# Positional bands of an attention block in blocks of 32 queries and 108 columns in place of 64 and 140

**Profile.** How to read it: one execution, slowest core, us unless ns; L and a number is a source line. 1 busy time by engine, 2 the same in 40 slices (tenths; PEclk the granted TensorE clock), 3 DMA queues, 4 the chain that set the end, 5 groups by cost and what they waited for, 6 DMA issues and landing times.

```text
span 396.8 us, 8362 instructions
## 1 busy us (share of the span) xinstructions
PE 364.3 (92%) x3010; PEld 273.7 (69%) x3018; DVE 248.7 (63%) x742; ACT 252.1 (64%) x511; POOL 139.1 (35%) x138
## 2 busy tenths in 40 slices
PE   9989699879999999998998668989999999999996
PEld 8687445434766455666775457868877988898795
DVE  1587521776434775887998957768754774454244
ACT  1434467446754759584797389879988677664620
POOL 0090000055421758375576866516340040121000
PEclk9989999999999999999999969999999999999999
DMA  7904456998299769758960500000000000000000
GB/s 255 391 14 138 119 223 224 247 233 272 88 217 240 206 154 231 200 172 183 180 123 0 211 2 1 2 0 2 0 2 28 0 2 0 28 2 0 29 0 28
DMA packets 57708, 44.12 MB, mean 111 GB/s; under 512 B 36180, under 2 KB 46812, under 8 KB 57411
## 3 DMA queue, kind: packets, MB, share of 16 engines
q1 hardware_dynamic: 50968, 38.98, 38.4%
q10 hardware_dynamic: 6699, 4.60, 3.8%
HBM read 21.65 MB, written 21.92 MB: 110 GB/s over the span
## 4 chain that ended last, share of the span: by engine, by line
PE 76%; DVE 12%; issue 4%; ACT 3%; POOL 2%; DMA 2%; DVEq 0%; SPq 0%; ACTq 0%; POOLq 0%
PE ps L1170 15%; PE ps L984 8%; PE ps L1010 7%; PE ps L1048 6%; PE ps L1153 4%; PE ps L968 4%; PE ps L963 4%; PE ps L1155 3%; PE ps L1154 3%; PE ps L1032 3%; PE ps L923 2%; PE ps L916 2%; DMA RP<-in_ew 2%; PE ps L1012 2%; PE ps L1074 1%
## 5 line engine op out<-in xcount | busy, mean ns | idle before, releaser
L432 POOL TENSOR_TENSOR RS<-RS,mx 128x1232 f32<-128x1232 f32 x16 | 35.9, 2249 | 86.3 <-DVE mx L768 86.3
L1170 PEld LDWEIGHTS ps<-RE,RP 128*128 128x128 f32 x512 | 60.0, 192 | 3.1 <-issue 1.3
L1170 PE MATMUL ps<-RE,RP 128*128 128x128 f32 x512 | 61.5, 276 | 0.4 <-DVE x L889 0.3
L668 ACT ACTIVATE RP<-ps,RL 128x512 f32<-128x512 f32 x64 | 43.8, 687 | 23.1 <-PE ps L1155 22.4
L889 DVE SCALAR_TENSOR_TENSOR x<-ps,RL,x 128x128 f32<-128x128 f32 x128 | 36.0, 344 | 31.7 <-PE ps L1170 30.4
L1010 PE MATMUL ps<-keysA,qT 128*128 128x512 f32 (+1 forms) x96 | 43.2, 531 | 4.2 <-DVE RS L762 2.8
L984 PEld LDWEIGHTS ps<-RP 64*64 64x64 f32 x1024 | 29.2, 132 | 25.7 <-issue 20.9
L984 PE MATMUL ps<-RP 64*64 64x140 f32 x1024 | 41.4, 288 | 2.8 <-DVE RP L754 1.5
L436 POOL TENSOR_TENSOR RS<-RS,fac 128x1232 f32<-128x1232 f32 x16 | 36.0, 2250 | 19.5 <-DVE fac L778 18.3
L1048 PE MATMUL ps<-outV,RT 128*128 128x128 f32 (+1 forms) x320 | 39.6, 280 | 0.3 <-DVE x L822 0.3
L1048 PEld LDWEIGHTS ps<-outV,RT 128*128 128x128 f32 (+1 forms) x320 | 37.8, 194 | 2.7 <-issue 2.3
(11 more groups left out here) (152 smaller groups left out, 698.9 us busy)
## 6 DMA issues: line engine op xcount, KB each, us to landing
skew_scratch<-RP SPq DMA_DIRECT2D x64, 280.0 KB, 3.1
RS<-skew_scratch SPq DMA_DIRECT2D x32, 308.0 KB, 5.8
vo_scratch<-RW ACTq DMA_DIRECT2D x1, 2464.0 KB
outV<-vo_scratch SPq DMA_DIRECT2D x4, 576.0 KB, 6.6
x<-in_x SPq DMA_DIRECT2D x4, 256.0 KB, 9.0
RE<-in_ew SPq DMA_DIRECT2D x1, 1024.0 KB, 4.9
RP<-in_ew SPq DMA_DIRECT2D x1, 1024.0 KB, 7.0
out<-x SPq DMA_DIRECT2D x4, 256.0 KB, 2.3
```

The source lines that it names most:

```text
L432: nc.gpsimd.tensor_tensor(s_heads(t), s_heads(t), wide(mx, t), ALU.subtract).then_inc(sm_sub, 1)
L668: nc.scalar.activation(ehT[:, k, :], ps[:, e1_bank(g, k), :], ACT.Silu, bias=eb1[:, k:k + 1]).then_inc(eh_done, 1)
L1170: last = nc.tensor.matmul(ps[:, e2_bank(g, e), D * k:D * k + D], ehT[:, 2 * e + i, P * k:P * k + P], ew2[:, 2 * e + i, :], start=(i == 0), ...
```

**Starting point.**

- time, median of 3 runs: 400.65 us (397.01 to 400.97)
- the profiled execution: time, span: 398.56 us, 396.8 us
- PE busy: 364.3 us (92%)
- ScalarE (ACT), VectorE (DVE), GpSimd (POOL) busy: 252.1, 248.7, 139.1 us
- matmuls of the bands (L984): 1024 records, 41.4 us busy, first at 48.0, last at 175.3 us
- copies of the bands, 128x280: ScalarE 64 of 392 ns, VectorE 32 of 447 ns
- store of the bands to scratch: 64 of 280 KB
- chain that ended last: PE 76%, DVE 12%, issue 4%, ACT 3%, POOL 2%, DMA 2%

**Reference program.**

```python
rpos = jnp.arange(Lq - 1, -Lk, -1).astype(jnp.float32)
head_r = (_pos_emb(rpos) @ Wr).reshape(-1, D_V, N_HEADS)
hq = (q @ Wq).reshape(Bq, Lq, D_K, N_HEADS)
hk = (k @ Wk).reshape(Bq, Lk, D_K, N_HEADS)
attn = jnp.einsum('bidn,bjdn->bijn', hq, hk)
idx = Lq - 1 - jnp.arange(Lq)[:, None] + jnp.arange(Lk)[None, :]
b_full = jnp.einsum('bidn,jdn->bijn', hq, head_r)
attn = attn + jnp.take_along_axis(b_full, idx[None, :, :, None], axis=2)
attn = attn + jnp.einsum('bjdn,d->bjn', hk, ub_w)[:, None, :, :]
attn = attn + jnp.einsum('jdn,d->jn', head_r, vb_w)[idx][None]
attn = softmax(attn / jnp.sqrt(D_MODEL), axis=2)
```

**Modification.** ROWS falls from 64 to 32, so WIN falls from 140 to 108, and a unit has four blocks of queries in place of two: 16 f32 matmuls of 108 columns on array tiles of 64 rows and 32 columns (eight such tiles) in place of 8 matmuls of 140 columns on 64x64 tiles (four). A copy from PSUM has 216 columns in place of 280, a store 216 KB in place of 280, and the shifted read of a tile is four transfers in place of two. The ring has nine slots in place of seven. ORDER is another list of the same steps; two stretches of it are shown, its start and that around the last `c` step.

```diff
-ROWS = P // 2
+ROWS = P // 4
 WIN = ROWS + J - 1
...
-BR = 7
+BR = 9
...
 ORDER = """
-hb0 ha0 bd0 bd1 bd2 hb1 ha1 bd3 ms0 bd4 hb2 bd5 ha2 bd6 bd7 bd8 ha3 bd9
+ha0 hb0 ha1 bd0 bd1 bd2 hb1 bd3 ha2 bd4 bd5 bd6 hb2 bd7 ha3 bd8 bd9 hb3
...
-pv9 c14 fd3 pu10 gs0 pt11 fi1 mx14 pu11 pv10 xb2 fx1 gx0 c15 mx15 nm12 nm13 fq1 ex14 gn0 sp0 ex15 gh0 pv11 vi3 pt12
+c14 mx14 gx0 c15 pu9 ex14 gn0 mx15 nm10 sp0 pv8 ex15 fi1 gh0 nm11 fx1 pv9 nm12 pt10 go0 rs0 pu10 fq1 pt11 nm13 pu11 fg4 pv10
...
 """
...
-                    for h in range(2):
+                    for h in range(P // ROWS):
                         src = skew[t][ROWS * h:ROWS * h + ROWS]
...
-                    dve.wait_ge(pos_in[t % SLOTS], 2 * 16 * (t // SLOTS + 1))
+                    dve.wait_ge(pos_in[t % SLOTS], P // ROWS * 16 * (t // SLOTS + 1))
...
-                        for h in range(2):
+                        for h in range(P // ROWS):
                             first = L - P * m - ROWS * (h + 1)
                             for side in range(2):
                                 half = halfrows(side)
-                                last = nc.tensor.matmul(ps[halfrows(h), band_bank(u, side), WIN * i:WIN * i + WIN],
+                                last = nc.tensor.matmul(ps[ROWS * h:ROWS * h + ROWS, band_bank(u, side), WIN * i:WIN * i + WIN],
```

More of the change, by code:

```diff
@@ L68 @@
 ORDER = """
-hb0 ha0 bd0 bd1 bd2 hb1 ha1 bd3 ms0 bd4 hb2 bd5 ha2 bd6 bd7 bd8 ha3 bd9 hb3 bd10 bd11 hb4 bd12 bd13 ha4 bd14 rd0 bd15 bd16 rd1 hb5 ha5 bd17 bd18 qw0 rd2 bd19 hb6 bd20 rd3 c0 vi0 vi1 ha6 bd21 mx0 ex0 bd22 bd23 c1 mx1 bd24 nm0 ex1 c2 bd25 hb7 bd26 pt0 pu0 mx2 bd27 ha7 nm1 ex2 c3 pt1 mx3 hb8 nm2 ha8 ex3 bd28 pv0 pu1 bd29 bd30 pt2 bd31 pv1 rd4 pu2 bd32 nm3 bd33 rd5 hb9 bd34 ha9 bd35 pv2 pt3 pu3 bd36 bd37 hb10 rd6 c4 ha10 bd38 bd39 mx4 pv3 rd7 ex4 c5 ya0 bd40 xb0 bd41 nm4 hb11 bd42 ha11 bd43 mx5 bd44 yx0 bd45 c6 ex5 bd46 nm5 rd8 ha12 pt4 hb12 yn0 mx6 bd47 c7 bd48 rd9 pu4 bd49 pt5 hb13 mx7 fs0 ha13 bd50 ex6 bd51 rd10 ha14 bd52 pu5 hb14 nm6 fn0 bd53 ex7 c8 fi0 bd54 mx8 pv4 bd55 fx0 bd56 rd11 c9 bd57 mx9 nm7 bd58 ha15 ex8 hb15 ex9 bd59 c10 bd60 mx10 nm8 bd61 nm9 pt6 bd62 bd63 pu6 ex10 pv5 fq0 c11 nm10 fg0 rd12 pt7 pv6 pu7 fh0 mx11 fg1 pt8 ft0 pv7 vi2 pu8 ya1 fg2 rd13 fh1 pt9 fh2 xb1 fd0 rd14 ft1 c12 mx12 fg3 pv8 yx1 pu9 ex11 c13 fd1 ft2 yn1 rd15 fh3 pt10 fs1 fd2 ex12 mx13 ft3 fn1 nm11 ex13 pv9 c14 fd3 pu10 gs0 pt11 fi1 mx14 pu11 pv10 xb2 fx1 gx0 c15 mx15 nm12 nm13 fq1 ex14 gn0 sp0 ex15 gh0 pv11 vi3 pt12 ya2 nm14 pu12 go0 fg4 rs0 pt13 pu13 yx2 pv12 yn2 fh4 fg5 ft4 pv13 fs2 rx0 fh5 fg6 rn0 pt14 fd4 pu14 nm15 ft5 fg7 fn2 pv14 fh6 rh0 m0.0 pt15 fi2 m0.1 fd5 pu15 ft6 fx2 xb3 rl0 m0.2 pv15 fq2 fh7 m0.3 rw0 fd6 ya3 fg8 m0.4 rb0 ft7 n0.0 yx3 fg9 m0.5 fh8 sp1 fd7 gs1 m0.6 ft8 n0.1 fh9 m0.7 fg10 ft9 m0.8 n0.2 gx1 yn3 fh10 fd8 m0.9 gn1 fs3 fg11 fd9 m0.10 gh1 m0.11 n0.3 ft10 fh11 go1 m0.12 rs1 n0.4 fn3 fi3 ft11 fd10 m0.13 n0.5 fd11 fx3 m0.14 gs2 rx1 n0.6 fq3 m0.15 rn1 n0.7 gx2 rh1 m1.0 m1.1 rl1 m1.2 m1.3 gn2 m1.4 m1.5 rw1 m1.6 m1.7 fg12 rb1 gh2 m1.8 n1.0 fg13 fh12 n1.1 m1.9 m1.10 n1.2 fh13 go2 rs2 m1.11 m1.12 ft12 fg14 m1.13 ft13 fd12 fh14 rx2 n1.3 n1.4 fg15 m1.14 fd13 rn2 n1.5 rh2 m1.15 fh15 m2.0 rl2 ft14 n1.6 m2.1 m2.2 fd14 ft15 m2.3 m2.4 rw2 m2.5 fd15 m2.6 m2.7 gs3 n1.7 m2.8 gx3 m2.9 rb2 n2.0 gn3 m2.10 m2.11 gh3 n2.1 m2.12 go3 rs3 n2.2 m2.13 m2.14 n2.3 rx3 n2.4 m2.15 rn3 n2.5 n2.6 m3.0 rh3 m3.1 m3.2 rl3 m3.3 n2.7 m3.4 m3.5 m3.6 m3.7 rw3 m3.8 m3.9 rb3 m3.10 m3.11 n3.0 m3.12 m3.13 n3.1 m3.14 m3.15 n3.2 n3.3 n3.4 n3.5 n3.6 n3.7
@@ new lines @@
+ha0 hb0 ha1 bd0 bd1 bd2 hb1 bd3 ha2 bd4 bd5 bd6 hb2 bd7 ha3 bd8 bd9 hb3 bd10 bd11 bd12 ha4 bd13 hb4 bd14 rd0 bd15 bd16 ha5 bd17 rd1 hb5 bd18 bd19 rd2 ha6 ms0 bd20 bd21 bd22 rd3 qw0 hb6 bd23 ha7 bd24 bd25 hb7 c0 bd26 bd27 bd28 hb8 bd29 mx0 bd30 ha8 ex0 c1 rd4 bd31 c2 bd32 nm0 vi0 vi1 bd33 bd34 mx1 ha9 hb9 bd35 rd5 ha10 ex1 c3 bd36 bd37 pt0 mx2 hb10 mx3 nm1 bd38 bd39 ex2 ha11 c4 bd40 pu0 rd6 bd41 pt1 nm2 mx4 hb11 ex3 bd42 bd43 nm3 pu1 ex4 rd7 pv0 bd44 nm4 pt2 ha12 pv1 rd8 c5 hb12 mx5 bd45 pu2 bd46 pt3 ex5 bd47 pu3 pv2 xb0 c6 pv3 ya0 bd48 pt4 bd49 rd9 yx0 mx6 bd50 nm5 ha13 bd51 rd10 c7 mx7 ex6 hb13 c8 bd52 pu4 yn0 bd53 ha14 pt5 nm6 fs0 ex7 bd54 mx8 rd11 hb14 bd55 fn0 c9 bd56 mx9 ha15 bd57 fi0 bd58 hb15 bd59 nm7 ex8 pu5 bd60 ex9 bd61 fx0 c10 bd62 mx10 nm8 bd63 pv4 fq0 ex10 c11 nm9 fg0 pt6 rd12 pv5 pu6 fg1 pt7 fh0 pv6 pu7 rd13 ft0 mx11 fg2 pv7 vi2 ya1 fh1 ft1 fg3 xb1 fh2 pt8 fd0 ft2 yx1 c12 fh3 yn1 rd14 mx12 rd15 ex11 fd1 c13 fs1 pu8 fd2 ft3 pt9 ex12 fn1 mx13 fd3 gs0 ex13 c14 mx14 gx0 c15 pu9 ex14 gn0 mx15 nm10 sp0 pv8 ex15 fi1 gh0 nm11 fx1 pv9 nm12 pt10 go0 rs0 pu10 fq1 pt11 nm13 pu11 fg4 pv10 rx0 fg5 pt12 fh4 rn0 fh5 pv11 vi3 ft4 ya2 nm14 pu12 fg6 rh0 m0.0 fd4 yx2 pt13 xb2 m0.1 rl0 ft5 fh6 pv12 m0.2 pu13 yn2 rw0 fs2 m0.3 pt14 rb0 m0.4 nm15 ft6 fd5 fg7 n0.0 fn2 m0.5 pv13 fi2 fh7 sp1 ft7 pu14 m0.6 fd6 fx2 pt15 fd7 gs1 m0.7 pv14 fq2 xb3 gx1 n0.1 fg8 m0.8 gn1 pu15 m0.9 fg9 gh1 m0.10 pv15 fh8 fh9 ya3 n0.2 m0.11 yx3 go1 rs1 ft8 n0.3 yn3 fg10 m0.12 ft9 fd8 fh10 n0.4 m0.13 rx1 fd9 fs3 ft10 m0.14 n0.5 fg11 rn1 m0.15 fn3 n0.6 fi3 fh11 fd10 rh1 n0.7 fx3 ft11 m1.0 rl1 m1.1 fd11 m1.2 fq3 m1.3 m1.4 rw1 m1.5 gs2 fg12 m1.6 m1.7 gx2 rb1 n1.0 m1.8 fg13 gn2 fh12 n1.1 m1.9 gh2 n1.2 m1.10 go2 ft12 rs2 fh13 m1.11 fg14 n1.3 ft13 m1.12 m1.13 rx2 fd12 n1.4 m1.14 m1.15 rn2 fd13 fg15 n1.5 rh2 fh14 m2.0 m2.1 fh15 rl2 n1.6 ft14 m2.2 m2.3 fd14 ft15 m2.4 m2.5 rw2 fd15 m2.6 gs3 m2.7 n1.7 m2.8 gx3 rb2 n2.0 m2.9 gn3 m2.10 m2.11 gh3 n2.1 m2.12 go3 m2.13 rs3 n2.2 m2.14 rx3 n2.3 n2.4 m2.15 rn3 n2.5 rh3 m3.0 m3.1 rl3 m3.2 n2.6 m3.3 m3.4 n2.7 m3.5 m3.6 m3.7 m3.8 rw3 m3.9 m3.10 rb3 n3.0 m3.11 n3.1 n3.2 m3.12 m3.13 n3.3 n3.4 m3.14 m3.15 n3.5 n3.6 n3.7
```

**Estimate beforehand.** The prediction took PE to bound the kernel. It summed 5 us from the bands and 3 to 4 us from the wait for the expert weights to 8 to 9 us off 400.65: 392.5 us, range 385.5 to 401.5.

**Effect.** Run time went down by 3.6%.

After the change the kernel takes 384.88 us (median of 4 runs, 382.34 to 386.29), against 399.56 us for the kernel before beside it: ratio 0.9639, 95% interval 0.9594 to 0.9684, 14.7 us less. The profiled execution took 385.06 us, its span is 383.3 us, 13.5 us under that of before.

A forecast was written before the change was run, and what follows sets the result against it.

The forecast's parts named there:

- PE bounds the kernel: Whole kernel: PE sets the time, and the matmuls of the bands are a part of its chain.
- Eight array tiles stream side by side: Bands: eight tiles stream together in place of four, two units take 0.89 us in place of 1.11; 5 us counted.
- The way to the other side: Bands: only four tiles stream or issue separates them, 17 us more, 414 us in all; slower by over 1% 0.14.
- The wait for the expert weights: After the last content step: the load starts earlier with PE work beside it; 3 to 4 of 6.67 us idle recovered.
- The step that failed: New list: last content step moves ahead of value products of tiles 8 to 10 and two tiles' transposes; 3 to 4 us.
- Shorter copies and smaller stores are off the chain: Copies of the bands: ScalarE and VectorE some 8 us less together, mostly off the chain, as is the smaller store.

**Why the prediction was wrong: right way, a sum that was too small.**

The prediction forecast 392.5 us, 8 to 9 us less, with a range down to 385.5; measured were 384.88 us, 14.7 us less. The main cause of what it missed: the new list of steps closes idle time of PE (TensorE, the matmul engine) around the bands, the matmuls of the positional term, and it does so fully only with nine slots of the ring in place of seven. In the two profiles PE's idle time ahead of the load of the expert weights falls by 6.1 us, and the sum had no term for it. Most of that lies between 40 and 100 us: PE idles there for 8.64 us before, 6.05 with the new list alone, 6.35 with the new list, the blocks of 32 and seven slots, and 4.40 with nine slots as well.

- **PE bounds the kernel: right.** It is busy for 92% of the span before and 94% after. Of the 13.5 us between the two spans 4.7 are busy time and 8.8 idle time of PE.
- **Eight array tiles stream side by side: right; the size was a little off.** 18 to 24 matmul records are open at a time in place of 8 to 12. The prediction took 0.89 us for two units in place of 1.11, 0.22 less, or 7 us over the 32 pairs, and counted 5. Two whole units measured 1.05 us in place of 1.18, 0.13 us a pair, or 4.2 us over 32 pairs; busy time of the bands fell by 4.0 us, from 41.4 to 37.4. With the new order and seven slots in both, going to the blocks of 32 took the ratio from 0.9818 to 0.9728, 3.6 us of 400, the same size, though the intervals are about 0.005 wide to either side. With the old order the blocks and the nine slots gave 5.5 us. The way to the other side that the prediction named, only four tiles at a time and 17 us more, did not come.
- **The wait for the expert weights: right, but not by itself.** 3 to 4 us were counted as recovered, because the new list starts the load earlier and leaves PE work to do beside it; idle time in the 30 us from the load's start fell from 8.45 to 5.41 us. The load starts 19.7 us earlier, but that is no gain by itself: more work is left behind it. With the blocks and the ring as after the change, and the new list only up to the value product of tile 7 (`pv7`), the kernel had a ratio of 0.9722; the rest of the list brings it to 0.9639, 3.3 us of 400. With the old list up to there and the new one behind, it took 396.31 us, ratio 0.9949, no better than the 394.8 us, 0.9862, of the blocks and the ring alone, although PE's idle time at the load was as short (5.63 us).
- **The step that failed: the order was read at one place alone.** The sum took from the new list only the stretch around the last content step, and put the rest of the list at nothing without a reason. With the new list alone, old blocks and seven slots, the kernel took 392.31 us, ratio 0.9818. With the new list only up to the value product of tile 7, and blocks and ring as after the change, it took 388.36 us, 0.9722, against 0.9862 for blocks and ring with the old list throughout: 5.6 us by the front of the list, while the wait at the load stayed at 8.24 us. Which of the moves in the front does it was not tried singly; the lines that vanish from PE's waits are those of the content matmuls (3.3 us), of the first transposes and of one copy of the queries (0.8 us each). With the new list alone and seven slots the same lines are gone but for one: a content matmul still waits 1.8 us for VectorE to empty a bank, where it was 1.9 before.
- **The ring: left out of the sum.** With the whole change but seven slots the kernel took 389.22 us, 0.9728 (0.9677 to 0.9779) against 0.9639 (0.9594 to 0.9684) with nine, 3.6 us, and ScalarE and VectorE waited 7.0 and 6.5 us for stores to leave their slots, of which nothing is seen with nine. The kernel before has no wait of a copy for a store with seven slots: the new order makes it, the further slots take it away. With it a content matmul waits 1.7 us for VectorE, which the store held up. Of the 4.5 us by which the profile with seven slots is longer, 2.5 are idle time of PE and 2.0 busy time, with the granted clock at 0.57 in the 4 us behind that wait. Nine slots of 4 x 108 words are 3,888 words of a partition, seven of 4 x 140 are 3,920, so the smaller window gives the two slots for nothing. That it is needed for them is not shown: nine slots with windows of 140 columns, 5,040 words, were not run, and with the new order they may close the same waits.
- **Shorter copies and smaller stores are off the chain: nothing speaks against it.** With blocks, copies and stores all small and the old list, the kernel took 394.8 us, 5.5 less, where the bands alone account for some 4. The copies of the bands took ScalarE and VectorE 5.5 us less together (24.9 to 21.6 and 14.3 to 12.1 us), not the 8 that were forecast: with 23% fewer columns a copy became 13 to 15% shorter.

So the change parts, as ratios to the kernel before, into: the order alone 0.9818, with the blocks 0.9728, with the nine slots as well 0.9639. The steps hang on each other; the ring of nine without the blocks was not tried with either order, and the last two steps, 0.009 each, stand against intervals of 0.005 to either side.

**What to carry to other kernels.**

Where a change brings a new order of work for engines that run in order, go through all of that engine's waits, stretch by stretch, and ask of each what the new list would put in its place; a reading of the one stretch with the largest wait gave 3 to 4 us here, and with blocks and ring in place the list was worth 8.9 (ratio 0.9862 to 0.9639). A new order can need more buffers than the old one: two further slots were worth as much here, 3.6 us, as the smaller blocks, so ask which waits the new order would make with the buffers that there are. And a load that starts 20 us earlier is worth only the idle time that it takes from the engine that bounds the kernel.

**What the runs showed of the hardware.**

Matmul records with 64x32 weights and 108 columns follow each other closely on eight tiles: 64 of them, each with its weight load, take 1.05 us from the first start to the last end, about 16 ns a record. The Trainium skill states in "TensorEngine Tiling (Array Packing)", Performance Considerations, Instruction Overhead, that each matmul has about 60 cycles of overhead on TRN2. By an estimate from that figure, at 2.4 GHz and if the overhead kept all records apart whatever their tile, 64 records would be 25 ns apart and take 1.6 us; the trace does not show that. Counted once for each f32 matmul, which stands as two records, the same estimate gives 0.8 us, and the measured 1.05 us does not speak against it.

The granted clock falls behind the load's wait in the profile after too. PE is busy for 0.99 of 4 us there, and the next 4 us, all busy, run at a granted clock of 0.50, 1.2 GHz in place of 2.4 (columns as in the stretches above):

```profile
204.00:208.00 4.00, 3.35 (x28) 3.13 (x28) 3.83 (x9) 1.13 (x2) 2.19 (x2) 1.00 0.55 233
208.00:212.00 4.00, 0.99 (x4) 0.99 (x5) 3.86 (x6) 3.97 (x7) 3.89 (x2) 0.77 0.00 0
212.00:216.00 4.00, 4.00 (x20) 3.65 (x18) 3.61 (x13) 3.08 (x8) 3.52 (x5) 0.50 0.00 0
```

So this idle stretch of PE cost more than its own length. The 30 us from the load on show the same granted clock, 0.89, before and after the change, so this is no part of the difference between these two profiles. A wait of 1.7 us was followed by such a fall in one profile and not in another: with the whole change but seven slots PE was busy for 2.35 us from 88 to 92 us, and the next 4 us, all busy, ran at 0.57; with the new list alone it waited 1.8 us at the same place and was busy for 2.18 us from 88 to 92 us, and the next 4 us, all busy too, ran at 1.00.
